# A gated scan over graph nodes: pre-zeroed columns, a split update and a joint update gate

### What does this kernel compute?

```python
d = jnp.sum(adj, axis=-1)
dinv = jnp.where(d != 0, 1.0 / jnp.where(d != 0, d, 1.0), 0.0)
norm_adjT = jnp.swapaxes(adj, 1, 2) * dinv[:, :, None]

def step(h, i):
    x = jnp.take(h_e, i, axis=1)
    row = jnp.take(norm_adjT, i, axis=1)
    x_par = jnp.einsum('bj,bjd->bd', row, h)
    iou = x @ W_ioux.T + b_ioux + x_par @ W_iouh.T + b_iouh
    r, z = jnp.split(iou, 2, axis=1)
    r, z = (jax.nn.sigmoid(r), jax.nn.sigmoid(z))
    hc = jnp.tanh(x @ W_coux.T + b_coux + x_par * r @ W_couh.T + b_couh)
    h_new = z * x_par + (1.0 - z) * hc
    h = jax.lax.dynamic_update_slice(h, h_new[:, None, :], (0, i, 0))
    return (h, None)
...
x = _layernorm(x + h_out, axis=-1)
```

### Which lines change?

- The adjacency slices are zeroed where needed before they are handed to the kernel, so `mask_columns` goes, and products wait for the load alone.
- The coefficients of all sub-blocks (`adj_pairs` times `dinv`) are formed once at the start of the scan by VectorE, stored to `pairs_dv`, and loaded from there; `coefficients` goes from GpSimd.
- GpSimd's `update` forms the column of the node after next (`bgn`) first and apart, then the rest; VectorE waits for that column only, and later in the node.
- The update gate's bias is added by TensorE, two more pieces in `own` for each sub-block; the gate is then one activation for both halves of the features.
- At a block's end normalisation goes from VectorE to ScalarE as a scale and a shift; rows are stored four graphs at a time; eight groups fit, where four did.
- The copy `by_node` goes from GpSimd to ScalarE, as does `keep` of the first six sub-blocks; the features of the next block and its first sub-block are loaded before the block ends.

```diff
-            for it in range(SUPER):
-                def sub_loads(hf, s):
-                    i = hf * NS + s
-                    k = s % 2
-
-                    if s >= 2:
-                        sp.wait_ge(bg_done, it * NBG + (SUB - 2) * (i - 1))
-                        sp.sem_inc(sp_gate, 1)
-                        sp.wait_ge(xp_done, 2 * (it * NST + SUB * (i - 1)))
-                        sp.sem_inc(sp_gate, 1)
-                    u = it * NSU + i
-                    sp.dma_start(pairs[k][:], adj_pairs[u].partition_broadcast(P)).then_inc(sub_ld[k], 16)
+            for k, b in enumerate((b_ioux, b_iouh)):
...
+            sp.dma_start(pairs[0][0:NU, :], adj_pairs).then_inc(raw_ld, 16)
+            sp.dma_start(dv[0][0:NU], dinv).then_inc(raw_ld, 16)
+            sp.wait_ge(pairs_scaled, SUB - 1)
+            sp.dma_start(pairs_dv, pairs[0][0:NU, :]).then_inc(pairs_st, 16)
+            sp.wait_ge(pairs_st, 16)
+
+            def sub_loads(u):
+                    k = u % 2
+
+                    if u >= 2:
+                        sp.wait_ge(bg_done, (SUB - 2) * (u - 1))
+                        sp.wait_ge(xp_done, 2 * SUB * (u - 1))
+                    sp.dma_start(pairs[k][:], pairs_dv[u].partition_broadcast(P)).then_inc(sub_ld[k], 16)
                     sp.dma_start(dv[k][:], dinv[u].partition_broadcast(P)).then_inc(sub_ld[k], 16)
                     sp.dma_start(diag[k][:], adj_diag[u]).then_inc(sub_ld[k], 16)
                     for g in range(NG):
                         sp.dma_start(dvd[k][:, g, :], dinv[u, g * GB:(g + 1) * GB].unsqueeze(0).to_broadcast(
                             [SUB, GB, SUB])).then_inc(sub_ld[k], 16)
 
-                for hf in range(2):
-
...
-                        if g >= 2:
...
+                sp.wait_ge(own_done, blk * NS + 1)
+                sp.dma_start(feats[:], x3T[blk]).then_inc(feats_ld, 16)
+                sub_loads(blk * NS)
+                sp.wait_ge(h_done, blk * BLK + 1)
+                for g in range(NO):
+                    if g >= 2:
+                        sp.wait_ge(blk_full, blk * NO + g - 1)
+                    if g == 2:
+                        sp.dma_start(feats0, x3T0[blk]).then_inc(feats_ld, 16)
+                    sp.dma_start(cols[g % 2], adj_cols[blk, g]).then_inc(cols_ld[g % 2], 16)
+                for s in range(1, NS):
+                    sub_loads(blk * NS + s)
...
             def products(hi, g):
 
-                pe.wait_ge(cols_masked, hi * NO + g + 1)
+                pe.wait_ge(cols_ld[g % 2], 16 * (hi * (NO // 2) + g // 2 + 1))
                 pe.wait_ge(blk_evac, hi * NO + g + 1)
                 bank = (A, B)[g % 2][1]
                 for c in range(DC):
@@ -840,6 +843,13 @@
                 def own(hf, s, piece):
 
                     k2 = s % 2
+                    if piece >= 6 * DC:
+                        m = 2 + piece - 6 * DC
+                        bank, at = gate_at(m, k2)
+                        ins = whole(bank[:, at:at + SUB * NB], zrow[:, 0, (m - 2) * P:(m - 1) * P], ones[:], False, False)
+                        if piece == NPC - 1:
+                            ins.then_inc(own_done, 1)
+                        return
                     m, k = piece // DC, piece % DC
...
 
+            def by_node(k):
+
+                s = k % NS
+                act.wait_ge(own_done, k + 1)
+                if s == 0:
+                    act.wait_ge(feats_ld, 32 * (k // NS) + 32)
+                src = feats0 if s == 0 else feats[:, :, :, (s - 1) * SUB:s * SUB]
+                nc.scalar.activation(featq[:], src.rearrange("p c b q -> p c q b"), ACT.Copy).then_inc(featq_done, 1)
+
             for g in range(NO):
...
+                    by_node((it * 2 + hf) * NS + 1)
                     for s in range(NS):
                         for q in range(SUB):
...
                                 act.wait_ge(gate_full, 6 * n + (4 if m == 2 else m + 1))
                                 if m == 2:
 
                                     act.wait_ge(h_done, n + 1)
+                                    nc.scalar.activation(
+                                        g_z, Z[s % 2][:].rearrange("p (c n) -> p c n", c=DC)[:, :, q * NB:(q + 1) * NB],
+                                        ACT.Sigmoid).then_inc(gate_done, 2)
+                                    continue
                                 pre = gate_of(m, s, q)
-                                nc.scalar.activation((pre, g_z[:, m % 2, :], g_c[:, m % 2, :])[m // 2], pre,
+                                nc.scalar.activation(g_c[:, m % 2, :] if m >= 4 else pre, pre,
                                                      ACT.Tanh if m >= 4 else ACT.Sigmoid,
                                                      bias=bias[:, m:m + 1]).then_inc(gate_done, 1)
...
+                        if s < NS - 2:
+                            by_node((it * 2 + hf) * NS + s + 2)
+                        else:
+                            keep()
...
                             nc.scalar.activation(newrows[:, s, :, :].rearrange("p g d -> p (g d)"), T[:],
                                                  ACT.Copy).then_inc(rows_done, 1)
+                        if s < NS - 2:
+                            keep()
+                    def end_norm(p):
+                        act.wait_ge(rstd_done, ((it * 2 + hf) * NE // 2) + p + 1)
+                        for g in (2 * p, 2 * p + 1):
+                            y, scale, shift = (end_of(t, g)[:, 0] for t in (newrows, rs2, nb2))
+                            for b in range(EB):
+                                nc.scalar.activation(y[:, b, :], y[:, b, :], ACT.Identity, bias=shift[:, b:b + 1],
+                                                     scale=scale[:, b:b + 1]).then_inc(norm_done, 1)
+
                     for g in range(NE):
                         act.wait_ge(y_done, (it * 2 + hf) * NE + g + 1 + 1)
                         nc.scalar.activation(state[hf * BLK:(hf + 1) * BLK, g * EB:(g + 1) * EB, it, :],
                                              ends[g % RB][0:BLK, :].rearrange("p (b d) -> p b d", b=EB),
                                              ACT.Copy).then_inc(copied, 1)
+                        if g >= 3 and g % 2:
+                            end_norm((g - 3) // 2)
+                        if g == NE - 4 and not (final and hf):
+                            by_node((it * 2 + hf + 1) * NS)
                         if g >= 3 and g % 2 and not (final and hf):
                             evacuate(it * 2 + hf + 1, (g - 3) // 2)
+                    end_norm(NE // 2 - 1)
                     if not (final and hf):
                         evacuate(it * 2 + hf + 1, NO - 1)
 
...
@@ -1121,22 +1125,27 @@
 
                     i = hf * NS + s
                     m = SUB - 2 - q
+                    if q == 0:
+                        pool.wait_ge(sub_ld[s % 2], SLD * (it * NS + hf * NS // 2 + s // 2 + 1))
                     pool.wait_ge(h_done, it * NST + i * SUB + q + 1 + 1)
                     c = pairs[s % 2][:, pair_at(q):pair_at(q + 1)].rearrange("p (b m) -> p b m", b=NB)[:, :, 1:]
-                    for d in range(DC):
-                        h = fresh[:, d, :, q, :].unsqueeze(3).to_broadcast([P, NG, GB, m])
-                        step(nc.gpsimd.tensor_tensor(bgt[:, d, :, 0:m].rearrange("p (g b) m -> p g b m", b=GB),
-                                                     c.rearrange("p (g b) m -> p g b m", b=GB), h, ALU.mult))
-                    to = sums[:, :, :, s * SUB + q + 2:(s + 1) * SUB]
-                    nc.gpsimd.tensor_tensor(to, to, bgt[:, :, :, 0:m], ALU.add).then_inc(bg_done, 1)
+                    near = c[:, :, 0].rearrange("p (g b) -> p g b", b=GB).unsqueeze(1).to_broadcast([P, DC, NG, GB])
+                    step(nc.gpsimd.tensor_tensor(bgn[:].rearrange("p c (g b) -> p c g b", b=GB), near,
+                                                 fresh[:, :, :, q, :], ALU.mult))
+                    to = sums[:, :, :, s * SUB + q + 2]
+                    nc.gpsimd.tensor_tensor(to, to, bgn[:], ALU.add).then_inc(bg_done, 1)
                     pool.wait_ge(bg_done, it * NBG + i * (SUB - 2) + q + 1)
+                    if m > 1:
+                        for d in range(DC):
+                            h = fresh[:, d, :, q, :].unsqueeze(3).to_broadcast([P, NG, GB, m - 1])
+                            step(nc.gpsimd.tensor_tensor(bgt[:, d, :, 0:m - 1].rearrange("p (g b) m -> p g b m", b=GB),
+                                                         c[:, :, 1:].rearrange("p (g b) m -> p g b m", b=GB), h, ALU.mult))
+                        to = sums[:, :, :, s * SUB + q + 3:(s + 1) * SUB]
+                        step(nc.gpsimd.tensor_tensor(to, to, bgt[:, :, :, 0:m - 1], ALU.add))
 
                 for hf in range(2):
-                    sources(hf, 0)
-                    coefficients(hf, 0, 0, SUB - 1)
...
                             sources(hf, s + 1)
```

(117 more changed lines are left out.)

93 lines of the change are left out of this document (24 added, 69 removed).

### What did one profiled run look like?

How to read it: one execution, slowest core, us unless ns; L and a number is a source line. 1 busy time by engine, 2 the same in 40 slices (tenths; PEclk the granted TensorE clock), 3 DMA queues, 4 the chain that set the end, 5 groups by cost and what they waited for, 6 DMA issues and landing times.

```text
span 4907.6 us, 118112 instructions
## 1 busy us (share of the span) xinstructions
PE 4229.7 (86%) x45025; PEld 3097.5 (63%) x45025; DVE 2454.3 (50%) x9191; ACT 1393.4 (28%) x4299; POOL 1739.8 (35%) x3144
## 2 busy tenths in 40 slices
PE   7998999999999999999859789797988979789796
PEld 5555555556565565655547677676776767677674
DVE  3444444444444444444415555555555555565556
ACT  2222222222222222222114333243332424333243
POOL 1111111111111111111116466464655646466465
PEclk9999999999999999999979999898999989999898
DMA  2111011110111111111061210212102020110201
GB/s 87 30 30 43 26 43 30 30 43 31 37 30 30 43 34 34 30 30 43 13 218 29 65 40 18 87 24 82 28 23 83 24 81 24 61 49 19 87 24 24
DMA packets 271630, 221.70 MB, mean 45 GB/s; under 512 B 171232, under 2 KB 231264, under 8 KB 270176
## 3 DMA queue, kind: packets, MB, share of 16 engines
q1 hardware_dynamic: 248160, 182.17, 12.8%
q0 software_dynamic: 6144, 16.79, 1.6%
q10 hardware_dynamic: 16896, 16.78, 1.1%
HBM read 165.29 MB, written 50.40 MB: 44 GB/s over the span
## 4 chain that ended last, share of the span: by engine, by line
PE 27%; DVE 7%; POOL 5%; issue 3%; ACT 3%; DMA 3%; SPq 1%; ACTq 1%; DVEq 0%; POOLq 0%
PE A L813 9%; PE X L819 5%; PE B L813 4%; PE Z L813 4%; DMA newrows<-in_adj_cols 2%; POOL bgt L1128 2%; POOL sums L1131 2%; PE A L819 2%; PE Z L819 2%; PE B L819 2%; DVE newrows L1307 1%; ACT T L1006 1%; DVE bc L1245 1%; DVE T L1247 1%; DVE xz L1252 1%
## 5 line engine op out<-in xcount | busy, mean ns | idle before, releaser
L239 PE MATMUL O<-w,hT 128*128 128x256 f32 x2048 | 466.1, 381 | 25.9 <-ACT hT L333 25.9
L222 PE MATMUL HP<-w,agg 128*128 128x512 f32 x1024 | 456.9, 594 | 12.1 <-ACT agg L338 12.1
L239 PEld LDWEIGHTS O<-w,hT 128*128 128x128 f32 x2048 | 386.5, 190 | 125.6 <-issue 77.3
L1128 POOL TENSOR_TENSOR bgt<-pairs,newrows 128x192 f32<-128x192 f32 (+5 forms) x768 | 298.9, 389 | 456.6 <-DVE newrows L1260 419.5
L813 PE MATMUL A<-xz,wh_iou 128*64 128x64 f32 x4096 | 291.2, 234 | 132.4 <-DVE xz L1252 105.6
L519 DVE TENSOR_TENSOR hb<-HP,b1r 128x512 f32<-128x512 f32 x256 | 176.9, 691 | 452.9 <-PE HP L222 452.9
L452 POOL TENSOR_SCALAR ve<-mv 128x4 f32<-128x4 f32 x96 | 21.9, 228 | 1018.0 <-DVE mv L553 1018.0
L813 PEld LDWEIGHTS A<-xz,wh_iou 128*64 128x64 f32 x4096 | 205.1, 136 | 276.7 <-DVE xz L1252 229.4
L813 PE MATMUL A<-newrows,state 128*64 128x64 f32 x4096 | 175.8, 268 | 205.6 <-ACT state L1027 134.9
L1006 ACT ACTIVATE A<-A,bias 128x32 f32<-128x32 f32 x512 | 134.2, 262 | 757.4 <-PE A L813 757.4
L446 POOL TENSOR_SCALAR rr<-ss 128x1 f32<-128x1 f32 x128 | 57.9, 452 | 802.4 <-ACT sqj L345 802.4
(11 more groups left out here) (139 smaller groups left out, 9004.0 us busy)
## 6 DMA issues: line engine op xcount, KB each, us to landing
adj_in<-in_adj SPq DMA_DIRECT2D x32, 1024.0 KB, 5.5
pairs<-in_adj_pairs SPq DMA_DIRECT2D x64, 448.0 KB
x_in<-in_x SPq DMA_DIRECT2D x32, 512.0 KB, 6.3
x<-xa SPq DMA_DIRECT2D x32, 512.0 KB, 3.0
state<-x ACTq DMA_DIRECT2D x32, 512.0 KB, 10.6
newrows<-in_adj_cols SPq DMA_DIRECT2D x32, 512.0 KB, 4.1
sel<-in_adj_cols SPq DMA_DIRECT2D x32, 512.0 KB, 4.5
out<-newrows POOLq DMA_DIRECT2D x128, 128.0 KB, 2.4
```

What stands on the lines that cost most here:

```text
L222: last = nc.tensor.matmul(HP[q][:], agg[s][:, c, t * P:t * P + P], w1[:, c, q * 512:q * 512 + 512], start=(c == 0), stop=(c == DC - 1))
L239: last = nc.tensor.matmul(O[t % 2][:, 0:D], lhsT, rhs, start=(k == 0), stop=(k == len(pairs) - 1))
L1128: step(nc.gpsimd.tensor_tensor(bgt[:, d, :, 0:m].rearrange("p (g b) m -> p g b m", b=GB), c.rearrange("p (g b) m -> p g b m", b=GB), h, AL ...
```

### What were the times without the change?

| what | value |
|---|---|
| median of three runs | 4903.31 us (4902.1 to 4911.16) |
| profiled execution, its own time | 4909.49 us |
| its span | 4907.6 us |
| busy: PE, DVE, ACT, POOL | 4229.7 (86%), 2454.3 (50%), 1393.4 (28%), 1739.8 (35%) us |
| first node's `xp` of the 1st and of the 4th block starts at | 2550.3 and 3444.0 us, so 297.9 us for a block |
| nodes of the 1st block end, its end section starts | about 2776 us, so about 72 us of the 297.9 are the end section |
| load of a block's features (`feats` and `feats0`) | 1792.0 and 256.0 KB |
| last block: last row computed at, span ends | 4856.8 and 4907.6 us |

### What happened to the run time?

New time over old: 0.9678, so faster.

The changed kernel takes 4748.59 us (4746.91 to 4749.77, four runs) against 4906.70 us before, a ratio of 0.9678 with a 95% interval of 0.9661 to 0.9694: 158 us less. Its profiled execution took 4748.12 us, with a span of 4746.3 us.

A forecast was written before the change was run, and what follows sets the result against it. Block ends were taken as bound by load, VectorE and product in series, nodes by waits for GpSimd and gate operations. 4903 - 168 (ends) - 10 (last end) - 20 (nodes) + 5 (preparation) = 4710; predicted 4712 us, range 4650 to 4785.

The forecast's parts named there:

- The nodes: 64 sub-blocks of 8 nodes: net gain of 0.3 us per sub-block, 20 us in all.
- The ends: 7 ends between blocks: from about 72 us each to some 48 us, 24 x 7 = 168 us less.
- the two slice buffers: Ends between blocks: said to bound a changed end together with TensorE, at some 48 us.
- a product would take 4 to 5 us: Ends between blocks: 8 products of 4 to 5 us with their transposes, some 48 us an end.
- The move of the normalisation: Block ends: 256 of VectorE's 390 ns go to ScalarE, among the causes of 24 us less per end.
- The last end: End of the last block, without products: VectorE sheds normalisation, 32 x 0.4 = 12 us less latency, say 10.
- Preparation once at the start: Start of the scan: scaling all pairs first, through a store and a reload, costs perhaps 5 us once.
- The term for the pieces: Sub-blocks: two more TensorE instructions of 407 ns each, up to 1 us where it has no idle time left.
- the shorter wait for GpSimd: Nodes: each waits 0.44 us for GpSimd's long update; the near column alone would be ready sooner, no separate gain given.
- The joint gate: Nodes: two update-gate operations take 0.44 us together; one of 64 elements should give back about 0.15.
- The rival: Sub-blocks and ends: bias pieces wholly on path, ends bound by slices, ScalarE adds about 1 us per sub-block; 4960 us, slower 0.03.
- The other half: Block ends: they stay bound by slices landing behind other transfers, stands moved from VectorE to TensorE; within 4960 us, slower 0.03.

### Why was the prediction right, and where it was wrong?

The forecast was 4712 us, with a range of 4650 to 4785; measured were 4748.59 us, 158 us below the kernel before. The main cause of the measured outcome is the 7 ends between blocks, which fell from 496.1 to 317.9 us. Two things do it together. The pass over each adjacency slice left VectorE, so that load, VectorE and product no longer run in series: with the pass put back the ends took 381.2 us. And the 1792 KB of features and the ten loads of two sub-blocks' coefficients no longer stand in the queue ahead of the third slice: with these loads put back the ends took 399.6 us (which of the two kinds matters more was not tested). With the masks taken out of the kernel before and nothing else they took 401.8 us, bound by the third slice and by VectorE's own work, 2.6 to 3.0 us for each of 16 groups. The nodes came out 47 us worse than forecast, with the wrong sign; the time stayed within the range because the ends, of which the mechanism was right, are by far the larger part and gave 10 us more than asked.

- **The ends, forecast 24 us each, 168 in all: right.** They gave 25.5 us each, 178 in all, and an end is bound by TensorE, as was said; the two slice buffers, which the forecast named beside it, do not show. In the trace products of 3.88 us follow each other with the transposes between, two in 9.75 us. That a product would take 4 to 5 us was a guess that came true because TensorE hardly pauses now: before the change, after its pauses, the same product took 5.2 to 6.7 us, in stretches with a granted clock of 0.63 to 0.88. The move of the normalisation, which the forecast put among the causes here, gave nothing: with it back on VectorE the ends took 315.0 us.
- **The last end, forecast 10 us: right,** 12.6 us. This is the one place where moving the normalisation to ScalarE pays: back on VectorE it cost 8.2 us there and nothing at the other seven ends.
- **Preparation once at the start, forecast +5 us:** right in size as far as can be told: +2.3 us ahead of the first node in the two traces compared, but that stretch ends at 2552.5 to 2557.1 us in the six kernels with the preparation and at 2545.6 and 2550.3 us in the two without, so 2 to 12 us. The very first sub-block took 36.5 us besides, 3.4 more than its like in later blocks; why was not tried.
- **The nodes, forecast -20 us: wrong, +27 us; this is the step that failed.** The bias of the update gate became two products of one row a sub-block on TensorE. The forecast counted two instructions of 407 ns for them; the trace has four, two for each product, which took 1.13 us together. The forecast took them as costing "up to 1 us where it has no idle time left" and netted this to a gain of 0.3 us a sub-block. The term for the pieces was mis-sized: without them, the rest unchanged, the nodes took 1772.7 us instead of 1837.9, so they cost 65 us, 1.0 us for every one of the 64 sub-blocks on average. In the first of a block they stand on the path by themselves and hold up a copy on ScalarE as well. Some 11 of the 65 us lie around the handover from the first to the second sub-block, which ran at a granted clock of 0.50 in five of eight blocks. Without the pieces the first node behind it was long in one block of eight, but with the pieces and the loads put back only in two, so that the pieces bring it about is not shown. The other node terms were near: with the gate's bias back on ScalarE the nodes took 1784.7 us, 26 below the kernel before; which part of it is the shorter wait for GpSimd and which the work taken off it was not taken apart. The joint gate was overrated: 0.15 us a node was forecast, and in the last sub-block, which has no pieces, a node gained 0.08 us (eight nodes 23.39 to 22.79 us), in all 12 us over the kernel. In three sub-blocks of eight it gained nothing: their time is the same to 0.01 us with and without it, which fits TensorE setting the pace there.
- **The rival, that the bias pieces lie wholly on the path (64 x 1 us): true in that half.** The other half, that the ends would stay bound by landing slices, was false: no load stands in the chain of any of the seven ends.

The gate part of the change is thus a loss of 53 us inside a gain: with it alone undone the kernel took 4694.98 us.

Instructions of a product that contracts over one row took 417 ns where those over 128 rows took 407 ns (both 256 columns). The Trainium skill, "TensorE: Matmul & The Clock Gate", section "Why this matters for your kernels", says that a single product over 32 rows takes the time of one over 128; no product over 32 rows was run here, but the one over a single row fits it.

The Trainium skill, "DMA: Bandwidth & Descriptors", section "Queues, rings and completion order", says that each transfer engine takes the descriptors of one issuer's ring in ring order; the run with the loads put back fits it in part: the product of the third slice started 7 us after the slice's issue, where a slice otherwise lands in about 4. The larger part of the delay, the 10 us by which the issue itself came late, lies ahead of the rings.

### What carries over to other kernels?

Where an engine that works in order touches a loaded tile on its way to another engine, everything behind it waits for the load too; prepare the data so that the consumer waits for the load itself, and issue bulk loads, and rows of small ones, before the phase in which a single load is urgent. Look for both: here one alone was worth 94 us and the other at most 115 (with the normalisation, stores and row buffers changed too), both together 178. A bias added by a product over one row costs TensorE as much as a product over 128 rows (417 and 407 ns), so before it replaces an operand of an activation, see whether TensorE has idle time in that very stage.

### What did the runs show of the hardware?

The operation that applies the update gate to 64 elements a row without a bias tensor took 208 ns, less than the one for 32 elements with it (257 ns). Together the two old ones took 0.44 us, the new one 0.21. Four lines of a node of the changed kernel show why little of this reaches its end (start, duration, instruction, idle before it):

```profile
3465.54 0.21 ACT L1022 ACTIVATE T<-Z 128x64 f32<-128x64 f32 x1 [0.19 <-issue]
...
3465.85 0.23 DVE L1218 TENSOR_TENSOR T<-T,xz 128x64 f32<-128x64 f32 x1 [0.28 <-ACT T L1022]
...
3466.14 0.29 ACT L1027 ACTIVATE g_c<-A,bias 128x32 f32<-128x32 f32 x1 [0.39 <-PE A L816]
...
3466.46 0.19 DVE L1228 TENSOR_TENSOR bc<-T,g_c 128x32 f32<-128x32 f32 x1
```

VectorE waits 0.28 us for the gate (3465.85), but what it forms from it is next needed at 3466.46 us, when the candidate `g_c`, which comes from TensorE by another way, has just ended at 3466.43. A gate that is ready still earlier would wait for the candidate.

The pace of the same product depends on what came before it: 3.88 us (granted clock 1.00, which is the level of 2.4 GHz) where products follow each other, and 5.2 to 6.7 us after most pauses of TensorE in the kernel before. One case: TensorE was idle for 13.01 us before 3106.15 us, the granted clock was 1.00 up to 3095.5 us and 0.50, the level of 1.2 GHz, from 3097 on, and the product that then began took 5.82 us at a mean of 0.65; from 3112 to 3116 us the clock was 1.00 again. Some 40 us of the 178 are this (the first products of the pairs, 155.8 and 115.4 us). It happens in the nodes too. At the handover from the first sub-block to the second TensorE waits 1.15 us for ScalarE; in five of the eight blocks the granted clock then was 0.50 (3407 to 3413 us in one of them), the next eight instructions took 2.0 to 2.1 us instead of 1.16, and the node that followed 4.0 to 4.4 us instead of 3.55. In the other three blocks the same wait stood before instructions at full pace. With the loads put back behind the third slice only two blocks have such a long node, and most of the 8 us that its nodes took less lie there.
